# Key maximum kept as a running one in the gather pass; the node pass places its counting products between the node products

**Profiler page.** The page is one execution under the profiler, slowest core; times in us unless marked ns, Lnnn a source line. Parts: engine busy times, 40 slices in busy tenths (PEclk is TensorE's granted clock), DMA queues, the critical chain, the costliest instruction groups (busy, mean ns, idle before and its releaser), DMA issues.

```text
span 5484.5 us, 95070 instructions
## 1 busy us (share of the span) xinstructions
PE 4069.0 (74%) x18582; PEld 2913.6 (53%) x18583; DVE 2568.0 (47%) x8279; ACT 1610.6 (29%) x3841; POOL 3415.4 (62%) x3613
## 2 busy tenths in 40 slices
PE   4999777777777777776899767677766666665678
PEld 2555455556655555554556544455554444443557
DVE  6888655555555556665784322222211111112635
ACT  0222111111210000000223344455544444444534
POOL 0111477777777777777101477777777777775687
PEclk8999899998999889998999899989988888887599
DMA  2333455545455555554224433333333333334466
GB/s 79 133 126 126 130 139 143 140 140 142 143 146 160 160 159 160 161 156 128 84 73 135 132 113 113 112 112 113 112 113 112 113 113 113 114 108 133 128 121 105
DMA packets 398863, 691.25 MB, mean 126 GB/s; under 512 B 96400, under 2 KB 275392, under 8 KB 391796
## 3 DMA queue, kind: packets, MB, share of 16 engines
q0 software_dynamic: 171360, 435.98, 28.9%
q10 hardware_dynamic: 135244, 125.67, 7.9%
q1 hardware_dynamic: 92168, 128.55, 7.4%
HBM read 559.36 MB, written 130.78 MB: 126 GB/s over the span
## 4 chain that ended last, share of the span: by engine, by line
POOL 46%; issue 24%; PE 20%; DMA 5%; DVE 2%; SPq 1%; POOLq 1%; ACT 1%; ACTq 0%; DVEq 0%
POOL arena L693 45%; PE bank L2047 6%; DMA arena<-y_table,arena 3%; PE bank L2225 2%; PE bank L2275 2%; PE bank L2216 2%; PE bank L2030 1%; PE bank L1963 1%; PE bank L2414 1%; DMA out_x<-arena 1%; PE bank L2062 1%; PE bank L2382 1%; PE bank L2423 1%; PE bank L2287 1%; POOL out_x L963 1%
## 5 line engine op out<-in xcount | busy, mean ns | idle before, releaser
L2081 PE MATMUL bank<-arena 128*128 x7040 | 2046.0, 443 | 1076.8 <-SPq L518 843.4
L2081 PEld LDWEIGHTS bank<-arena 128*128 128x128 f32 x7040 | 1479.5, 219 | 1518.6 <-issue 1299.0
L693 POOL DMA_INDIRECT arena<-y_table,arena x1564 | 1492.6, 954 | 485.9 <-issue 462.5
L693 POOL DMA_INDIRECT arena<-z_table,arena x1564 | 1478.8, 946 | 492.3 <-issue 473.0
L1467 DVE TENSOR_TENSOR acc<-acc,bank 128x256 f32 x880 | 367.9, 418 | 1231.7 <-PE bank L2081 1215.2
L1149 ACT ACTIVATE arena<-iota,dl_t 128x128 f32<-128x128 f32 x1768 | 558.6, 387 | 263.1 <-PE bank L2343 260.8
L1511 DVE TENSOR_SCALAR arena<-iota,dl_t,arena 128x128 f32<-128x128 f32 x1764 | 501.0, 363 | 61.0 <-DVE arena L1506 32.9
L1153 ACT ACTIVATE arena<-arena,ones 128x512 f32<-128x512 f32 x442 | 318.9, 722 | 320.2 <-PE bank L2081 282.7
L895 POOL TENSOR_TENSOR arena<-arena,mhalf 128x1 f32<-128x1 f32 x49 | 50.1, 1023 | 510.7 <-DVE arena L1387 510.7
L2047 PE MATMUL bank<-arena 128*128 128x512 f32 x784 | 356.1, 608 | 7.8 <-issue 7.6
L1482 DVE TENSOR_SCALAR arena<-arena,node_at 128x512 bf16<-128x512 uint16 x443 | 163.9, 370 | 303.3 <-DMA arena<-dst_rows 292.7
(11 more groups left out here) (397 smaller groups left out, 5069.7 us busy)
## 6 DMA issues: line engine op xcount, KB each, us to landing
arena<-dst_rows ACTq DMA_DIRECT2D x444, 128.0 KB
y_table<-arena SPq DMA_DIRECT2D x49, 1024.0 KB
arena<-xn_t ACTq DMA_DIRECT2D x196, 128.0 KB
arena<-y_table,arena POOLq DMA_INDIRECT x1564
arena<-z_table,arena POOLq DMA_INDIRECT x1564
arena<-xn_by_expert SPq DMA_DIRECT2D x112, 129.5 KB, 2.5
xn_t<-arena ACTq DMA_DIRECT2D x98, 128.0 KB, 3.8
slice_weights_t<-arena ACTq DMA_DIRECT2D x49, 256.0 KB, 2.0
```

The source lines that it names most:

```text
L693: pool.indirect_dma_start(out=ring[:, at_:at_ + C], out_offset=None, in_=table, in_offset=bass.IndirectOffsetOnAxis(ap=idx_s[:, k:k + 1], ...
L2081: last = mm(bank[h % 2][:, 0:C], lhs[:, j, :], rows_, start=j == 0, stop=j == GRP - 1)
```

**Starting point.**

| what | before |
|---|---|
| runs, median (range) | 5498.62 us (5491.9 to 5499.14) |
| profiled execution, its time / its span | 5486.26 / 5484.5 us |
[...]
| TensorE, VectorE, ScalarE, GpSimd busy | 74%, 47%, 29%, 62% |
| chain that ended last, share of the span | GpSimd 46%, issue 24%, TensorE 20%, DMA 5% |
| node one-hots, 128x512 bf16 on VectorE (L1391) | x441, 302.6 us, 686 ns each |
| relation one-hots, 128x32 (L1391), both passes | x884, 175.5 us, 199 ns each |

**Task.**

```python
xn = _layernorm(x, axis=-1)
# relation convolution, 8 relations: mean of the sources' products for each target and relation
seg = dst * r + edge_type
sums = segment_sum(xn[src], seg, n * r)
cnt = segment_sum(ones, seg, n * r)
mean = (sums / maximum(cnt, 1.0)[:, None]).reshape(n, r, fin)
out = relu(einsum('nri,rio->no', mean, W) + xn @ W_root + bias)
# mixer: softmax of the keys over the nodes, so it needs a maximum over all nodes
q, k, v = split(xn @ Wqkv)
k = softmax(k, axis=1)
context = einsum('bnhd,bnhv->bhdv', k, v)
out = einsum('bnhd,bhdv->bnhv', q, context) * gate @ Wproj + bproj
```

**Patch.** The key product, its reduction and the global maximum leave the node pass. TensorE there works on one tile's four bank products with that tile's counts between them (2, 2, 2 and 3 groups), and turns the next tile after the third bank. The one-hots have two sets of buffers; the relation one-hots of a tile are made by one instruction in place of nine. In the gather pass the keys are computed transposed (channels on partitions), VectorE reduces a tile's maximum and updates the running one, ScalarE exponentiates with it as the bias, TensorE transposes the exponentials back, and VectorE adds each tile's context to a rescaled accumulator in SBUF. The context product moves from the third to the fourth group of a body.

```diff
-        c_oh = [ar.take(GRP * P, BF16).rearrange("p (j n) -> p j n", j=GRP) for _ in range(CPT)]
-        c_toh = [ar.take(GRP * R, BF16).rearrange("p (j n) -> p j n", j=GRP) for _ in range(CPT)]
+        c_oh = [[ar.take(GRP * P, BF16).rearrange("p (j n) -> p j n", j=GRP) for _ in range(CPT)] for _ in range(2)]
+        c_toh = [ar.take(CPT * GRP * R, BF16).rearrange("p (j n) -> p j n", n=R) for _ in range(2)]
...
-                        act.wait_ge(*upto("n0_km_mm", t_ - 1))
+                        act.wait_ge(*upto("n0_y_mm3", t_ - 1))
...
                     if m1 is not None and h == 1:
-                        act.wait_ge(*upto("m1_k_mm", m1 + 1))
+                        act.wait_ge(*upto("m1_gap", m1 + 1))
                         if due(m1):
-                            act.wait_ge(*upto("m1_ctx_mm", m1))
-                        act.activation(m_ek, bank[4][:, 0:C], ACT.Exp).then_inc(sem("m1_ek"), 1)
+                            act.wait_ge(*upto("m1_ekt_mm", m1))
+                        for k in range(KC):
+                            act.activation(m_ekt[:, P * k:P * k + P], bank[4][:, P * k:P * k + P], ACT.Exp, bias=m_low[:, k:k + 1]).then_inc(sem("m1_ekt"), 1)
+                        act.activation(m_keep, m_gap, ACT.Exp).then_inc(sem("m1_ekt"), 1)
                         act.wait_ge(*upto("m1_v_mm", m1 + 1))
                         alone(act)
                         if not is_last(m1):
                             load_keys(m1 + 1)
+                    if m1 is not None and h == 2:
+                        act.wait_ge(*upto("m1_ekt_mm", m1 + 1))
+                        if due(m1):
+                            act.wait_ge(*upto("m1_ctx_mm", m1))
+                        act.activation(m_ek, bank[6][:, 0:C], ACT.Copy).then_inc(sem("m1_ek"), 1)
...
-            def to_count(t, ks):
+            def to_count(t, s, ks):
 
                 for k in ks:
                     g = t * CPT + k
-                    if due(g - CPT + 1):
-                        dve.wait_ge(*upto("ct_mm", g - CPT + 1))
-                    one_hots(c_oh[k], P, dl_t, g).then_inc(sem("ct_oh"), 1)
-                    one_hots(c_toh[k], R, typ_t, g).then_inc(sem("ct_oh"), 1)
+                    if due(g - 2 * CPT + 1):
+                        dve.wait_ge(*upto("ct_mm", g - 2 * CPT + 1))
+                    one_hots(c_oh[s][k], P, dl_t, g).then_inc(sem("ct_oh"), 1)
 
             dve.memset(zerob, 0.0).then_inc(sem("zerob"), 1)
             for t, s, n in skewed(dve):
                 if t[0] is not None:
                     t_, s_, n_ = t
                     variance("n0", xin[s_], stats[s_], mv[s_], veps[s_][:, 0:1], t_, (f"n0_in{s_}", 16 * (n_ + 1)))
-                    to_count(t_, (0, 1))
+                    if due(t_ - 1):
+                        dve.wait_ge(*upto("ct_mm", CPT * (t_ - 1)))
+                    dve.tensor_tensor(c_toh[s_], iota[:, 0:R].unsqueeze(1).broadcast_to([P, CPT * GRP, R]),
+                                      span(typ_t, t_ * (CPT * GRP), CPT * GRP).unsqueeze(2).broadcast_to([P, CPT * GRP, R]), ALU.is_equal).then_inc(sem("ct_toh"), 1)
+                    to_count(t_, s_, (0, 1))
                     dve.wait_ge(*upto("n0_rstd", t_ + 1))
                     if due(t_ - 1):
                         dve.wait_ge(*upto("n0_t", t_ - 1))
                     dve.tensor_scalar(xn[s_][:, 0:C], xin[s_], mv[s_][:, 0:1], rstd[s_][:, 0:1], ALU.subtract, ALU.mult).then_inc(sem("n0_xn"), 1)
-                    to_count(t_, (2, 3))
+                    to_count(t_, s_, (2, 3))
...
-                if s[0] is not None:
-                    t_, s_, n_ = s
-                    if t[0] is not None:
-                        to_count(t[0], (4, 5, 6, 7, 8))
-                    dve.wait_ge(*upto("n0_km_mm", t_ + 1))
-                    dve.tensor_reduce(at(kmax, t_), bank[6][:, 0:C].rearrange("p (k n) -> p k n", k=KC)[:, :, 0:rows_of(t_)],
-                                      AX, ALU.max).then_inc(sem("n0_km"), 1)
-                elif t[0] is not None:
-                    to_count(t[0], (4, 5, 6, 7, 8))
+                    to_count(t_, s_, (4, 5, 6, 7, 8))
             dve.wait_ge(*upto("n0_gmv", NT))
             dve.tensor_scalar(grstd[:, :], gmv[:, :, 1], EPS, None, ALU.add).then_inc(sem("n0_gvar"), 1)
-            dve.wait_ge(*upto("n0_km", NT))
-            dve.tensor_reduce(kmax1, kmax.rearrange("p t k -> p k t"), AX, ALU.max).then_inc(sem("kmax"), 1)
-            dve.wait_ge(*upto("kmax_mm", 1))
-            dve.tensor_scalar(negmax, bank[0][0:1, 0:C], -1.0, None, ALU.mult).then_inc(sem("negmax"), 1)
-
             dve.wait_ge(*upto("ct_mm", NT * CPT))
             chain(dve.tensor_copy(cnt[:, :, :], bank[7][:, 0:NT * R].rearrange("p (w r) -> p w r", r=R)))
...
+            def context_so_far(m):
+
+                dve.wait_ge(*upto("m1_ctx_mm", m))
+                dve.wait_ge(*upto("m1_ekt", 3 * m))
+                for k in range(KC):
+                    dve.scalar_tensor_tensor(m_ctx[:, k, :], m_ctx[:, k, :], m_keep[:, k:k + 1], bank[2 + k][:, 0:P + 1],
+                                             ALU.mult, ALU.add).then_inc(sem("m1_acc"), 1)
+
             def mixer_keys(m, h, added):
 
+                if h == 0 and due(m):
+                    context_so_far(m)
                 if h == 1:
+                    r = rows_of(m)
+                    dve.wait_ge(*upto("m1_k_mm", m + 1))
+                    dve.tensor_reduce(m_red, bank[4][:, 0:C].rearrange("p (k n) -> p k n", k=KC)[:, :, 0:r], AX, ALU.max, negate=True).then_inc(sem("m1_red"), 1)
+                    dve.wait_ge(*upto("m1_red", m + 1))
+                    if due(m):
+                        dve.wait_ge(*upto("m1_ekt", 3 * m))
+                    dve.tensor_tensor(m_low, m_old, m_red, ALU.min).then_inc(sem("m1_low"), 1)
+                    dve.wait_ge(*upto("m1_low", m + 1))
+                    dve.tensor_tensor(m_gap, m_low, m_old, ALU.subtract).then_inc(sem("m1_gap"), 1)
+                    dve.wait_ge(*upto("m1_gap", m + 1))
+                    dve.tensor_copy(m_old, m_low).then_inc(sem("m1_old"), 1)
+                    dve.wait_ge(*upto("m1_old", m + 1))
                     dve.wait_ge(*upto("m1_v_mm", m + 1))
                     if due(m):
                         dve.wait_ge(*upto("m1_ctx_mm", m))
...
                     dve.tensor_tensor(at(acc, m), at(acc, m), bank[5][:, C:2 * C], ALU.add).then_inc(sem("m1_root"), 1)
                     dve.wait_ge(*upto("m1_root", m + 1))
                 if h == 2:
-                    dve.wait_ge(*upto("m1_ek", m + 1))
+                    dve.wait_ge(*upto("m1_ekt", 3 * m + 3))
                     dve.scalar_tensor_tensor(g_a, wg1_sum, gmv_at(m), bank[4][:, C:C + 64], ALU.mult, ALU.subtract).then_inc(sem("m1_ga"), 1)
                     dve.wait_ge(*upto("m1_ga", m + 1))
                     if due(m):
...
             def mixer_context(h):
 
                 if h == 0:
-                    dve.wait_ge(*upto("m1_ctx_mm", NT))
+                    context_so_far(NT)
+                    dve.wait_ge(*upto("m1_acc", KC * NT))
                     for k in range(KC):
-                        chain(dve.reciprocal(cden[:, k:k + 1], bank[2 + k][:, P:P + 1]))
-                        chain(dve.tensor_scalar(bdc[:, k, :], bank[2 + k][:, 0:P], cden[:, k:k + 1], None, ALU.mult))
+                        chain(dve.reciprocal(cden[:, k:k + 1], m_ctx[:, k, P:P + 1]))
+                        chain(dve.tensor_scalar(bdc[:, k, :], m_ctx[:, k, 0:P], cden[:, k:k + 1], None, ALU.mult))
...
-            def count(t, ks, ws):
+            def count(t, s, ks, ws):
                 for k in ks:
                     g = t * CPT + k
-                    pe.wait_ge(*upto("ct_oh", 2 * g + 2))
+                    pe.wait_ge(*upto("ct_oh", g + 1))
+                    pe.wait_ge(*upto("ct_toh", t + 1))
                     for j in range(GRP):
-                        last = mm(bank[7][:, bass.ds(ws[k - ks[0]], R)],
-                                  c_oh[k][:, j, :], c_toh[k][:, j, :], start=False, stop=False, skip_group_check=True)
+                        last = mm(bank[7][:, bass.ds(ws[k], R)],
+                                  c_oh[s][k][:, j, :], c_toh[s][:, GRP * k + j, :], start=False, stop=False, skip_group_check=True)
                     last.then_inc(sem("ct_mm"), 1)
 
-            def count_beside(t, ks):
-                if t is not None:
-                    count(t, ks, windows(pe, t * CPT + ks[0], len(ks), cnt_at, (NT - 1) * R))
+            def turn(t, s, n):
+                pe.wait_ge(*upto("n0_xn", t + 1))
+                if due(t):
+                    pe.wait_ge(*upto("n0_xnt", t))
+                transposes(bank[4], xn[s]).then_inc(sem("n0_t"), 1)
 
             for t, s, n in skewed(pe):
-                tc = t[0]
-                if s[0] is not None:
-                    t_, s_, n_ = s
-                    pe.wait_ge(*upto("n0_xnt", t_ + 1))
```

(79 more changed lines are left out.)

**After the run.** The kernel now needs 0.86% less time.

| what | before | after |
|---|---|---|
| median (range) | 5497.01 us (5491.9 to 5499.14) | 5450.32 us (5448.65 to 5452.52) |
| ratio, 95% interval | | 0.9914 (0.9902 to 0.9926), 47 us less |
| profiled execution's span | 5484.5 us | 5448.3 us |
| first to last start of a node product | 494.6 us | 454.0 us |
| last node product to first gather | 19.9 us | 18.0 us |

A forecast was written before the change was run, and what follows sets the result against it. The prediction took TensorE to bound the node pass and GpSimd's unbroken gathers to hide the gather pass's new work. Savings of 25 us over 49 tiles and about 2 at the end took 5498.6 to about 5472 us, range 5450 to 5495.

The forecast's parts named there:

- In the node pass TensorE sets the pace.: Node pass: TensorE is the limit, with 494.6 us between first and last node product, 10.1 us a tile.
- The key product that leaves costs 1.14 us a tile: Node pass: the removed key product is worth about 55 us over 49 tiles, not all of which comes back.
- About 9.5 us, estimated. That saves 0.5 us on 49 tiles, 25 us.: Node pass: a tile's products, counts, transposes, copies and switching sum to about 9.5 us after the change.
- the 9.98 of the one step that was used: Node pass before: one tile taken as 2.85 us from its transposes plus 7.13 us of node products.
- 0.6 to 0.9 were allowed: Node pass: time put down for twenty-four counts of a tile, in us.
- 7.13 in one piece were put down: Node pass: a tile's sixteen node products were expected to take 7.13 us, as before.
- the forecast's term of 0.1 to 0.2 us for switching: Node pass: allowance of 0.1 to 0.2 us a tile for switching, in the sum of about 9.5 us.
- TensorE idles about 0.7 us for ScalarE's copies: Node pass: the last twelve counts cover 0.3 us of the 1.07 us of copies, leaving about 0.7 us idle.
- With two buffer sets VectorE no longer waits for TensorE: Node pass: VectorE also loses a reduction and the small one-hots, so it stays behind the limit.
- The end of the node pass gives about 2 us.: End of node pass: dropping the maximum's reduction and product gives about 2 us more.
- The gather pass absorbs the new work.: Gather pass: about 1.5 us more VectorE work in 49 bodies and two more transposes, counted as nothing.
- The way to a slower kernel that was named: Gather bodies: longer chain uses up the lead, about 1.3 us in each of 49, 64 us, about 5535; slower 0.09.

**Why the prediction was right in its direction and too small.**

**Main cause of the measured outcome.** The change is 0.9914 of the time before (0.9902 to 0.9926), 47 us, and 40.6 of the 43.9 us by which its trace reaches the gathers earlier are in the node pass, 494.6 to 454.0 us. Along the chain of waits through the node pass the key product gives back 47.8 us and the count products 41.7 us, in part because the last twelve of a step now run while TensorE waits for ScalarE's copies anyway. Those waits take 35.9 us of it back, the node products 10.3 us and the transposes 2.8 us. Whether any of this is saved hangs on an instruction that the prediction did not price: a register load in TensorE's stream, one `TENSOR_LOAD` that fetches the columns for the counts from a table in SBUF, and holds up what stands behind it: in the steps shown with a hole the next work started 0.15 to 0.3 us after the load had ended. Five kernels beside the one before show it (times in us; the parts are shares of the chain of waits of the node pass, "waits" with what ran on other engines):

| kernel | ratio | node pass | node products | counts | key product | transposes | waits | granted clock |
|---|---|---|---|---|---|---|---|---|
| before | | 494.6 | 352.1 | 68.4 | 47.8 | 10.5 | 15.7 | 0.99 |
| only the maximum moved, loads as they were | 0.9991 (0.9982 to 1.0001) | 495.7 | 368.9 | 67.1 | | 10.5 | 49.2 | 0.95 |
| the same, loads three values at a time under long products | 0.9933 (0.9916 to 0.9949) | 466.8 | 363.6 | 50.3 | | 10.5 | 42.4 | 1.00 |
| only the new order, key product kept, one load of nine values at the start of the step | 1.0196 (1.0179 to 1.0213) | 605.7 | 408.1 | 40.5 | 47.8 | 13.3 | 95.9 | 0.91 |
| the same, loads three values at a time, counts three, three and three | 0.9943 (0.9926 to 0.9959) | 468.5 | 352.9 | 41.0 | 47.8 | 13.3 | 13.6 | 0.99 |
| the change | 0.9914 (0.9902 to 0.9926) | 454.0 | 362.4 | 26.7 | | 13.3 | 51.6 | 0.99 |

Before, a load of five values stood between two blocks of counts, and the key product's 1.0 us ran under it. With only the product gone the idle time at that place grows from 0.23 to 0.88 us in most steps, and the node products lose 16.8 us in stretches of lower granted clock (0.95 over the node pass, 0.99 before): the two together are what the product gave. With the product kept and the loads spread under long products the kernel is already about 30 us faster than before. In the change one load of nine values falls under the fourth node product, the last counts and ScalarE's copies. In three of four steps the copies end last, 0.76 us of idle; in the fourth the load ends at 461.0 + 2.17 = 463.2 us, behind the copies (463.11), and the idle time is up to 1.00 us. From the 468.5 us of the order with the key product and spread loads, the change has 14.5 us less. This is not the price of the key product alone: its 47.8 us and 14.3 us of counts are gone, but 38.0 us of waits and 9.5 us of node products have come, and the loads stand elsewhere. The old order with the key product and spread loads, which would part order and loads, was not run.

**"In the node pass TensorE sets the pace."** Right: the chain of waits of the kernel before runs through TensorE from one step to the next, with 1.00 us of key product (L2062) and a piece without a releaser behind it; the load of five values (L591) ran from 504.5 to 505.7 us:

```profile
504.20 0.22 PE bank L1963 x2
504.42 0.38 PE bank L2030 x16
504.80 1.00 PE bank L2062 x8
505.80 0.23 issue
506.02 1.16 PE bank L2030 x20
507.18 6.99 PE bank L2047 x16
...
L591 PEldq TENSOR_LOAD <-cnt_at x1: 1233/1233/1233, 504.5 to 504.5; - x1
```

**"The key product that leaves costs 1.14 us a tile", of which the copies take a part back.** This is the step that failed. The forecast priced the reordered counts as pure work, put the register loads at nothing without a reason, and took the gain from the missing product. Moving the product alone gave a ratio of 0.9991 and a node pass of 495.7 us; keeping it in the new order with the nine values in one load gave 605.7 us, and 468.5 us with three loads of three. The 0.23 us called "issue" between the key product and the next counts stood right behind a load of 1.23 us, which ended at 505.7 us, and was read past. The product's price was also 1.00 us on the chain and not 1.14, as the row's end is modelled.

**"About 9.5 us, estimated. That saves 0.5 us on 49 tiles, 25 us."** Mis-sized. The terms of the sum add up to 9.2 to 9.6, so that 9.5 stands near their upper end. The steps are 9.2 us, each fourth 9.4, 454.0 / 49 = 9.27 us; before they were 494.6 / 49 = 10.09, not the 9.98 of the one step that was used, as three steps of 11.6 to 11.7 us fell in stretches of lower granted clock (0.81 over their sixteen node products, 1.00 over those at 456.84). The gain is 0.83 us a tile. Two thirds of the 0.34 us beyond the forecast are in the step after: three blocks of eight counts take 0.18 us each on the chain, 0.54 together, where 0.6 to 0.9 were allowed. Against that the node products take 1.98 + 1.82 + 1.82 + 1.73 = 7.35 us in four pieces, where 7.13 in one piece were put down: 0.22 us more. No run shows the forecast's term of 0.1 to 0.2 us for switching by itself; it was the author's estimate, and these 0.22 us stand in its place. The chain of waits of the kernel after, and the load of that step:

```profile
454.04 1.98 PE bank L2078 x4
456.01 0.18 PE bank L2057 x8
456.20 1.82 PE bank L2078 x4
...
458.20 1.82 PE bank L2078 x4
460.02 0.18 PE bank L2057 x8
460.20 0.28 PE bank L1989 x2
460.48 1.73 PE bank L2078 x4
...
462.73 0.39 ACT arena L1013
463.12 0.34 issue
...
L595 PEldq TENSOR_LOAD <-cnt_at x1: 2169/2169/2169, 461.0 to 461.0; - x1
```

**TensorE idles about 0.7 us for ScalarE's copies.** Right in size: 0.76 and 0.97 us in two steps in a row, the second with the load ending last.

**"With two buffer sets VectorE no longer waits for TensorE", so it stays behind the limit.** It did stay behind the limit, but the second set gives nothing: with one set of the large one-hots the ratio was also 0.9914 and the node pass 453.7 us.

**The end of the node pass gives about 2 us.** Right, 19.9 to 18.0 us.

**The gather pass absorbs the new work.** Right. VectorE's new instructions take about 1.5 us in a body (66 us in the 44 bodies between 700 and 1580 us), and with this gather pass and the old node order the gathers took 1968.0 us from first to last, for 1967.9 before. The way to a slower kernel that was named, a longer chain in the gather bodies, did not come; the danger lay in the node pass, where the key product kept in the new order, with one load of nine values, made the kernel 2% slower.

**What stays open.** Why the same load of nine values is covered in the change, but not with 1.0 us more of key product ahead of it (454.0 to 605.7 us), is shown in part. In the step above of the change the load starts at 461.0 us, while products until 462.49 are still to run, and takes 2.17 us. With the key product behind the last counts it starts at 465.8 us, with work until 467.11, and takes 3.16 us; with thirty-six counts ahead of it at 456.4 us, with work until 456.48, and 4.27 us. So it starts later against the end of the work, and it is longer. Why its start slips and why its length changes no run shows. The lengths, and with them the idle times, repeat every four steps (in the change three loads of 2.17 us and one of 0.85). Nor is it shown whether it is idle time that lowers the clock, and which: with the maximum moved the waits were 49.2 us at a granted clock of 0.95, with the loads spread 42.4 us at 1.00, and in the change 51.6 us at 0.99.

**What to carry to other kernels.**

Look in the source view of the line that makes the load for one that ends just ahead of the end of such a hole. Place the loads behind long instructions, not behind a burst of short ones (in the order with all counts last, 477.4 us of node pass in place of 742.1), and no more values at a time than those cover (in the order with the key product, 468.5 us with three loads of three in place of 596.6 with one of nine). Before pricing work that leaves, ask what it had been covering: here 1.0 us of products hid all but 0.23 us of a wait that was 0.88 us without them. Then look at the granted clock: with all counts last the node products took 103 us more beside the 161 us of waits, and from 350 to 450 us the clock was 0.77 in place of 1.00.

**What the runs showed of the hardware.**

A load of nine register values from a table in SBUF is one instruction of TensorE's stream, and its length is far from fixed: 0.84 to 2.19 us in the change (median 2.17), with all counts last 0.88 for the first and 2.47 to 4.50 for the others (median 4.30). Loads of three values, spread over the new order, took 0.76 to 2.35 us (1.13). In the steps shown with a hole, work behind such a load began 0.15 to 0.3 us after it had ended.

With the longer idle time came slower products. With all counts last TensorE stood 4.3 us in a step, and the twelve node products after it took 7.21 us at a granted clock of 0.75; with the load moved, twelve took 5.41 us at 1.00. Of the 265 us between the two node passes 161 are waits and 103 are slower node products. The windows view from 350 to 450 us has a granted clock of 0.77 of full speed in the first kernel and 1.00 in the second (the third figure from the end). In the order with the key product, between one load of nine values and three of three, 82 of 137 us are waits and 55 node products, at a granted clock of 0.91 and 0.99.

```profile
350.00:450.00 100.00, 71.02 (x331) 33.83 (x332) 52.17 (x117) 16.61 (x31) 6.30 (x14) 0.77 0.24 87
```

```profile
350.00:450.00 100.00, 89.47 (x547) 43.68 (x546) 79.00 (x177) 27.29 (x51) 9.00 (x20) 1.00 0.36 131
```
